# A distance kernel's VectorE two key tiles ahead of its copying, rows replaced engine by engine, key columns loaded per batch, and routing written out in pairs of tiles

**Trace summary.** One profiled execution on the slowest core, in us unless ns is written; L12 is line 12 of the kernel. 1 busy time (PEld: TensorE's weight loads), 2 busy tenths in 40 slices (PEclk: granted clock), 3 DMA queues, 4 the chain that ended last, 5 costly groups with the idle time before them and its releaser, 6 DMA issues. The chain is left out here.

```text
span 14977.5 us, 299919 instructions
## 1 busy us (share of the span) xinstructions
PE 13826.7 (92%) x102408; PEld 12328.9 (82%) x102408; DVE 12095.3 (81%) x15582; ACT 11562.9 (77%) x13844; POOL 8207.3 (55%) x5814
## 2 busy tenths in 40 slices
PE   8999679999999999999999999999999978897599
PEld 6878459998999998999999999998888867776366
DVE  3444679999999999999999999998888889666444
ACT  3322359999999999999999999999777778897222
POOL 0000369998999999999999999996000000000100
PEclk9999789999999999999999999999999999998699
DMA  2000432232223313313322332232000044001300
GB/s 97 17 32 15 131 116 83 73 89 89 77 78 98 108 38 105 102 46 104 96 84 72 88 92 79 74 99 79 20 24 19 19 188 188 24 24 31 93 30 24
DMA packets 1143018, 1102.91 MB, mean 74 GB/s; under 512 B 101312, under 2 KB 1020032, under 8 KB 1134032
## 3 DMA queue, kind: packets, MB, share of 16 engines
q1 hardware_dynamic: 1030576, 693.09, 16.1%
q10 hardware_dynamic: 56832, 226.50, 4.4%
q0 software_dynamic: 55200, 178.83, 3.8%
HBM read 709.81 MB, written 388.43 MB: 73 GB/s over the span
## 5 line engine op out<-in xcount | busy, mean ns | idle before, releaser
L1536 ACT ACTIVATE distances_diff<-distances_aq,distances_ks 128x1024 f32<-128x1024 f32 x7680 | 8005.7, 1155 | 396.2 <-DMA distances_aq<-rows 140.3
L1482 PE MATMUL distances_d_ps<-ident,distances_diff 128*128 128x128 f32 x61440 | 7278.1, 277 | 309.6 <-ACT distances_diff L1536 294.9
L1482 PEld LDWEIGHTS distances_d_ps<-ident,distances_diff 128*128 128x128 f32 x61440 | 6778.8, 142 | 741.9 <-ACT distances_diff L1536 671.9
L1429 POOL TENSOR_TENSOR distances_p_acc<-distances_p_acc,distances_p_max 128x1024 f32<-128x1024 f32 x2048 | 4885.1, 2385 | 49.1 <-POOL distances_p_acc L1429 0.9
L1585 DVE SCALAR_TENSOR_TENSOR distances_m_ps<-distances_bq,distances_ks,distances_m_ps 128x1024 f32<-128x1024 f32 x2560 | 3282.8, 1282 | 224.8 <-DMA distances_bq<-rows 223.1
L1585 DVE SCALAR_TENSOR_TENSOR distances_m_ps<-distances_fq,distances_ks,distances_m_ps 128x1024 f32<-128x1024 f32 x2560 | 3284.6, 1283 | 2.8
L1424 POOL TENSOR_SCALAR distances_p_max<-distances_pq,distances_pks 128x1024 f32<-128x1024 f32 x2048 | 2279.7, 1119 | 0.0
L873 DVE TENSOR_TENSOR l_t<-l_t_ps,l_t 128x512 fp32r<-128x512 f32 x1024 | 690.2, 687 | 350.7 <-ACT l_t L926 347.8
L399 PE MATMUL attend_o_ps<-attend_v,attend_t 128*128 128x256 f32 x4096 | 957.4, 379 | 0.0
L926 ACT CAST products_t<-products_t_ps 128x512 fp32r<-128x512 f32 x1024 | 596.1, 583 | 441.1 <-PE products_t_ps L775 368.9
L705 POOL DMA_DIRECT2D attended<-l_o x64 | 45.6, 712 | 1615.4 <-DVE l_o L895 1568.7
(11 more groups left out here) (192 smaller groups left out, 17659.9 us busy)
## 6 DMA issues: line engine op xcount, KB each, us to landing
dist<-distances_d SPq DMA_DIRECT2D x512, 512.0 KB, 3.4
distances_d<-dist SPq DMA_DIRECT2D x256, 512.0 KB, 4.9
l_s<-dist SPq DMA_DIRECT2D x32, 4096.0 KB, 12.1
distances_aq<-rows ACTq DMA_DIRECT2D x48, 2048.0 KB, 21.7
distances_fq<-rows ACTq DMA_DIRECT2D x16, 3072.0 KB, 16.6
distances_bq<-rows ACTq DMA_DIRECT2D x16, 3072.0 KB, 25.0
distances_pq<-rows POOLq DMA_DIRECT2D x16, 2560.0 KB, 11.8
parts<-project_sT POOLq DMA_DIRECT2D x64, 576.0 KB, 4.4
```

Source lines behind the costliest of these rows:

```text
L1429: pool.tensor_tensor(p_acc[:, u, :], p_acc[:, u, :], p_max[:, n % 3, :], ALU.add).then_inc(sum_done, 1)
L1482: mm = pe.matmul(d_ps[:, par, t * P:(t + 1) * P], src[:, t * P:(t + 1) * P], ident[:, :], is_transpose=True, start=start and t * P % BANK ...
L1536: act.activation(diff[:, (N_SCALAR * u + n) % TURN, :], aq_sb[:, n, :], ACT.Abs, bias=ks_sb[:, u, minus_k:minus_k + 1], scale=0.5).then_in ...
```

**Old kernel.**

| What | us |
|---|---|
| Time, median of three runs | 14974.42 |
| The profiled execution's own time | 14979.01 |
| Its span | 14977.5 |
| Busy in the span: PE / VectorE / ScalarE / GpSimd | 13826.7 / 12095.3 / 11562.9 / 8207.3 |
| First to last VectorE step of `distances` | 2052.7 to 10423.3 |
| ScalarE's Abs in `distances` (7680), busy / idle before | 8005.7 / 396.2 |
| First normalised tile in `route` to the last | 13785.7 to 14030.1 |

**Task.**

```python
B, N, E = 2, 4096, 64                      # as this kernel is fed
def _l1(q, k, v):
    d = jnp.sum(jnp.abs(q[:, :, None, :] - k[:, None, :, :]), axis=-1)
    return jnp.einsum('bnm,bme->bne', jax.nn.softmax(-d, axis=-1), v)
...
t = t + _L1_attn_ref(_ln_t(t), ...)
t = t + _L1_ffn_ref(_ln_t(t), ...)         # moe: tokens = _ln_t(t)
logits = tokens.astype(jnp.float32) @ router_w.astype(jnp.float32).T
probs = jax.nn.softmax(logits, axis=-1)
rw, re = jax.lax.top_k(probs, TOP_K)       # NUM_EXPERTS 8, TOP_K 2
```

**Modification.** In `distances`, each PSUM tile now gets `acc` of its own tile, and VectorE copies tile t out after it has computed tile t + 2 (`LEAD`), in place of tile t + 1. VectorE's rows are loaded by SyncE, in two parts of three rows for `fq` and for `bq`, each as soon as its last reader is done; ScalarE's queue loads only `aq`. The key columns of VectorE and ScalarE are loaded once a batch, and no longer once a tile (66 KB each time). ScalarE's and VectorE's instructions of a half pass are written out, without an inner loop. The two load routines and their places on SyncE's queue (`i` the query group, `h` the half pass, `u` the tile in a round of four):

```diff
+            def load_front(part, i, half):
+                n = SOME * part
+                sp.dma_start(fq_sb[:, n:n + SOME, :], rows_of(FRONT_AT[half] + n, SOME, i)
+                             ).then_inc(fq_in[part], 16)
+            def load_back(part, i, half):
+                n = SOME * part
+                sp.dma_start(bq_sb[:, n:n + SOME, :], rows_of(BACK_AT[half] + n, SOME, i)
+                             ).then_inc(bq_in[part], 16)
...
+                for b in back:
+                    sp.wait_ge(stored[b], 16 * (LOOP * h + (j if b < u else j - 1) + 2))
+                for b in reversed(back):
+                    sp.dma_start(d_sb[:, b, :, :], place(i, back[b], b)).then_inc(back_in[b], 16)
...
+                last_front = CHAIN0 + CHAIN * h + CHAIN - N_BACK - PERIOD
+                last_back = CHAIN0 + CHAIN * h + CHAIN - N_BACK
+                back = [{2: {0: 0, 1: 0}, 3: {2: 0}}, {0: {RING - 1: j}}]
                 for u in range(RING):
-                    back = (j if half else None) if u == 0 else (None if half else 0)
-                    leave(i, half, j, u, None if next_batch is None else (next_batch, 0), back)
-            for u in range(RING):
-                load_ks(0, 0, u)
+                    if after and u == 0:
+                        for part in range(2):
+                            sp.wait_ge(chain, last_front + 2 * SOME * (part + 1) - 1)
+                            load_front(part, *after)
+                    if after and u == 1:
+                        for part in range(2):
+                            sp.wait_ge(chain, last_back + SOME * (part + 1))
+                            load_back(part, *after)
```

TensorE's tile:

```diff
-                pe.wait_ge(d_copied, 1 + g)
...
+                pe.wait_ge(d_copied, EMPTY + g - 1)
                 for n in range(N_SCALAR):
                     if n == LATE:
-                        pe.wait_ge(chain, CHAIN0 + CHAIN * h + N_FRONT + PERIOD * (RING * j + u))
-                        turn(1 - u % 2, acc[:, 1 - u % 2, :], False, True).then_inc(d_ready, 1)
                         pe.wait_ge(sum_done, 1 + N_POOL * (g + 1))
                         turn(u % 2, p_acc[:, u, :], False, False).then_inc(p_turned, 1)
+                        pe.wait_ge(chain, CHAIN0 + CHAIN * h + N_FRONT + PERIOD * (RING * j + u)
+                                   + (N_BACK if last else PERIOD))
+                        turn(u % 2, acc[:, u % 2, :], False, False).then_inc(acc_turned, 1)
                     pe.wait_ge(abs_done, N_SCALAR * g + n + 1)
-                    turn(u % 2, diff[:, (N_SCALAR * u + n) % TURN, :], n == 0, False).then_inc(turned, 1)
...
+                    turn(u % 2, diff[:, (N_SCALAR * u + n) % TURN, :], n == 0, n == N_SCALAR - 1).then_inc(turned, 1)
```

ScalarE's tile:

```diff
                 for part, (first, end) in enumerate(PARTS):
-                    if fresh:
+                    if t == 0:
                         act.wait_ge(aq_in[part], 16 * (h + 1))
                     for n in range(first, end):
...
-                        act.wait_ge(turned, RING * N_SCALAR + N_SCALAR * g + n - TURN + 1)
-                        minus_k = E + SCALAR_AT[half] + n
-                        act.activation(diff[:, (N_SCALAR * u + n) % TURN, :], aq_sb[:, n, :], ACT.Abs,
-                                       bias=ks_sb[:, u, minus_k:minus_k + 1], scale=0.5).then_inc(abs_done, 1)
-                    if after:
+                        act.wait_ge(turned, TURNED0 + N_SCALAR * g + n - TURN + 1)
+                        act.activation(diff[:, (N_SCALAR * t + n) % TURN, :], aq_sb[:, n, :], ACT.Abs,
+                                       bias=aks_sb[:, half, t, n:n + 1], scale=0.5).then_inc(abs_done, 1)
+                    if after and t == TILES - 1:
                         act.wait_ge(abs_done, N_SCALAR * g + end)
                         load_part(part, *after)
-                        if part == 1:
-                            act.wait_ge(chain, CHAIN0 + CHAIN * (h + 1))
```

VectorE's steps and their order (removed lines left out; `front` and `back` are one step each of a chain that goes from tile to tile):

```diff
+            def front(h, half, t, n, before):
+                if t == 0 and n % SOME == 0:
+                    dve.wait_ge(fq_in[n // SOME], 16 * (h + 1))
+                m = m_ps[:, t % 2, :]
+                step(h, half, t, fq_sb[:, n, :], n, m if n else None, m, before)
+            def back(h, half, t, n, before):
+                if t == 0 and n % SOME == 0:
+                    dve.wait_ge(bq_in[n // SOME], 16 * (h + 1))
                 last = n == N_BACK - 1
                 if last:
+                    dve.wait_ge(acc_turned, TILES * h + t + 1)
+                step(h, half, t, bq_sb[:, n, :], N_FRONT + n, m_ps[:, t % 2, :],
+                     (acc if last else m_ps)[:, t % 2, :], before)
...
+            def take(i, half, t):
+                u = t % RING
+                h = 2 * i + half
+                dve.wait_ge(turned, TURNED0 + N_SCALAR * (TILES * h + t + 1))
                 to = d_sb[:, u, :, :]
                 if half == 0:
+                    dve.wait_ge(stored[u], 16 * (LOOP * h + t // RING + 1))
+                    dve.tensor_copy(to, d_ps[:, t % 2, :]).then_inc(d_copied, 1)
                 else:
+                    dve.wait_ge(back_in[u], 16 * (LOOP * i + t // RING + 2))
+                    dve.tensor_tensor(to, d_ps[:, t % 2, :], to, ALU.add).then_inc(d_copied, 1)
...
                 for n in range(N_FRONT):
+                    front(h, half, 0, n, n if n else -N_BACK)
+                take(*before, TILES - 1 - LEAD)
+                for t in range(TILES - 1):
+                    done = N_FRONT + PERIOD * t
+                    for n in range(N_FRONT):
+                        front(h, half, t + 1, n, done + 2 * n - 1 if n else done if t else 0)
+                        back(h, half, t, n, done + 2 * n)
+                    if t >= LEAD:
+                        take(i, half, t - LEAD)
+                    else:
+                        take(*before, TILES + t - LEAD)
```

In `route`, the loop over 32 rounds is written out; both tiles of a pair share one addition, one square root, one reciprocal, one copy and one store per tensor; inputs have four buffers in place of two, TensorE scores pair k - 1 after it has turned pair k, and VectorE adds and takes statistics of pair k + 1 before it normalises pair k (new lines only):

```diff
+            def root(k):
+                act.wait_ge(var_ready, 2 * k + 2)
+                if k >= 2:
+                    act.wait_ge(rstd_ready, k - 1)
+                act.activation(std[:, k % 2, :], mean_var[:, k % 2, :, 1], ACT.Sqrt, bias=eps[:, :]).then_inc(std_ready, 1)
...
+            def take_turned(k):
+                act.wait_ge(uT_ready, k + 1)
+                if k >= 2:
+                    act.wait_ge(l_ready, k - 1)
+                    act.wait_ge(uT_out[k % 2], 16 * (k // 2))
+                act.copy(uT_sb[:, k % 2, :, :, :], uT_ps[:, k % 2, :, :, :]).then_inc(uT_copied, 1)
...
+                dve.wait_ge(l_ready, k + 1)
+                dve.tensor_copy(logits[:, 2 * k:2 * k + 2, :], l_ps[:, k % 2, 0:2 * EXPERTS]).then_inc(l_copied, 1)
+            add(0)
+            statistics(0)
+            aggregate(0)
+            for k in range(NP):
+                more = k + 1 < NP
+                if more:
+                    add(k + 1)
+                invert(k)
+                if more:
+                    statistics(k + 1)
+                normalise(k)
+                if more:
+                    aggregate(k + 1)
```

More of the change, by code:

```diff
@@ L1308, in distances @@
     LATE = 6
+    LEAD = 2
     BIG = 3.4028234e38
@@ L1333, in distances @@
         aq_in = [a.sem(f"aq_in{n}") for n in range(len(PARTS))]
-        fq_in = a.sem("fq_in")
-        bq_in = a.sem("bq_in")
+        fq_in = a.pair("fq_in")
+        bq_in = a.pair("bq_in")
         pks_in = a.sem("pks_in")
-        ks_in = [a.sem(f"ks_in{u}") for u in range(RING)]
+        dks_in = a.pair("dks_in")
+        aks_in = a.pair("aks_in")
+        less_in = a.sem("less_in")
         preset = a.sem("preset")
@@ L1367, in place, with leave @@
+            def load_front(part, i, half):
[6 more added lines that the diff above has]
+                             ).then_inc(bq_in[part], 16)
             def place(i, j, u):
                 return out_tiles[:, bass.ds(i * QT, QT), bass.ds((RING * j + u) * P, P)]
-            def leave(i, half, j, u, next_ks, back):
+            def leave(i, half, j, u, back):
@@ L1382, in leave, with half_tiles @@
-                if back is not None:
-                    sp.dma_start(d_sb[:, b, :, :], place(i, back, b)).then_inc(back_in[b], 16)
-            def half_tiles(i, half, batch, next_batch):
+                for b in back:
+                    sp.wait_ge(stored[b], 16 * (LOOP * h + (j if b < u else j - 1) + 2))
+                for b in reversed(back):
+                    sp.dma_start(d_sb[:, b, :, :], place(i, back[b], b)).then_inc(back_in[b], 16)
+            def half_tiles(i, half, after):
+                h = 2 * i + half
@@ new lines, in half_tiles @@
+                    if after and u == 1:
+                        for part in range(2):
+                            sp.wait_ge(chain, last_back + SOME * (part + 1))
+                            load_back(part, *after)
+                    leave(i, half, j, u, back[half].get(u, {}))
+            for part in range(2):
+                load_front(part, 0, 0)
```

(125 more changed lines are left out.)

243 lines of the change are left out of this document (100 added, 143 removed).

**Estimate beforehand.** ScalarE, TensorE and VectorE were taken as busy throughout steady distances tiles, VectorE and DMA as bounding overlapped routing. 14974 - 305 (changeovers) - 110 (routing) = 14560 us, range 14450 to 14720 in 8 of 10 cases.

**After the run.** Change in run time: -1.3%.

The changed kernel takes 14776.42 us, the median of four runs (14773.8 to 14783.82), against 14974.76 us: 198 us less, a ratio of 0.9868 with a 95% interval of 0.9855 to 0.9881. The forecast was 14560 us, and 14450 to 14720 its range.

The account below looks back on a forecast made before the run.

Parts of the forecast that it names:

- Routing: In routing, overlapped pairs of tiles fall from 7.7 us to 4.2, bounded by VectorE and DMA near 3.6: 110 us less.
- What bounds a tile: In a steady stretch of distances, ScalarE's 15 Abs at 1.038 us take 15.57 us a tile; the change shortens none.
- What the changeovers lose: Distances takes 8410 us against 7972 for 512 steady tiles: 438 us lost, 27 for each of 16 half passes.
- Where a changeover's time was lost: Where rows are replaced, all 32 broadcast rows (16.8 MB, 52 us) are asked for almost together, DMA busy 0.94.
- ScalarE no longer issues VectorE's loads: At changeovers in distances, VectorE's row loads leave ScalarE; named among the gains, with no size of its own.
- What is left of one: Each changeover in distances falls from 27 us to about 8, so 16 x 19 = 305 us less.
- the one tile more of distance: VectorE, further from TensorE, has its 6.3 MB (20 us) asked for before ScalarE's 7.9 MB (24 us); transfers follow one another.
- the wait for the turned sum: In distances, VectorE's 87.8 us wait for a sum that TensorE turns only in the next tile goes.
- The rival to the other side: SyncE's distance stores and reloads queue behind VectorE's row loads; changeovers cost 42 us, total 15105; slower by over 0.2%: 0.04.

**Why the prediction was wrong in size, and right in direction.**

The main cause of the measured 198 us: at the end of a half pass VectorE's next rows are now asked for by SyncE, part by part, as soon as VectorE has read the old ones, and VectorE is done with those before ScalarE's last tile. ScalarE's queue no longer stands until VectorE is done, nor behind VectorE's loads, and the two engines' row transfers follow one another. A changeover (the end of one half pass and the start of the next) cost ScalarE 23.3 us and now costs 11.6, 176 us less over 15 of them; with the copying one tile behind it costs 10.8, and 27.4 if then VectorE's loads go back to ScalarE's queue, whole. Routing gave 70 more, and a slower start took 33 back. Direction and place were forecast rightly, the sum was not: 414 us were forecast.

**What bounds a tile.** Forecast: ScalarE's 15 Abs, 15.57 us, unchanged. Measured: 1.040 us per Abs before and 1.042 after, 15.60 and 15.63 us. This holds; the difference is 15 us over the stage, and its cause is open.

**What the changeovers lose.** The prediction took the 438 us between the stage's 8410 us and 512 steady tiles as the loss of 16 changeovers, 27 us each. This term was mis-sized. There are 15 changeovers at 23.3 us, 350 us. The rest was never theirs to give: 37 us before the first Abs, 24 in the first tiles, 14 after the last Abs, 15 from taking 1.038 us for an Abs that takes 1.040. Events near an edge have to be counted from the trace, not got by dividing a remainder.

**Where a changeover's time was lost.** The prediction laid it to 32 broadcast rows that are asked for almost together and land late. In the trace of before GpSimd's five had landed at every changeover before the first of the others were asked for, so 27 rows met, 14.2 MB. And from 2600 us on, ScalarE's waits for rows were 96.0 us of 324.7; 73.8 were waits for VectorE's last back step, ahead of the load that ScalarE had to ask for, and 120.4 its own load instructions (the last two of six held the queue for 2.2 and 3.7 us on average) and its outer loop's jumps. The rows' 96.0 us are gone but for 2.2, as forecast, and so are the 73.8; of the 120.4 there are 31.4 left. The prediction has this second part only in the words that ScalarE no longer issues VectorE's loads, without a price.

**What is left of one.** Forecast 8 us, measured 11.6: 305 us were expected from this term, 176 came. What took the place of the old waits is TensorE: ScalarE waits 105.5 us for it where it waited 34.5. In the changed kernel TensorE's outer loop jumps back after every half pass. At 11 of the 15 changeovers it then stands 7.1 us on average (77.6 together) with no instruction to run; at the other four ScalarE's own outer loop jumps back too, ScalarE stands 6.7 to 8.9 us, and TensorE waits for it. With TensorE's loop written out, the kernel took 14738.68 us, the changeover 8.9 us, and the hole at the 11 fell to 2.1 us; with ScalarE's row loads cut to four rows of 15 it fell to 3.9 us. So the hole is the jump's, and it is longer beside row transfers; that the code waits behind them is argued, not shown. The prediction looked for waits between engines and did not ask what the new loops do. The Trainium skill, page "Runtime: NRT & Kernel Launch", section "Instruction fetch mechanics", says that code is fetched in sequence by the sequencer's own DMA queue and that a taken branch to code outside the buffered window has to wait for a fetch, with a buffer of 2048 instructions for TensorE. By that rule the traces agree: the inner loop's jump back over 4 x 136 matmuls and as many weight loads, 1088 instructions, leaves 0.11 us between two matmul starts, while the outer one, over twice as many, costs 7.1 us. Another 3.3 us are ScalarE's own: in its last tile it stops four times for about 0.8 us to issue a load once its last result is written.

```profile
4661.41 4.29 ACT L1573 ACTIVATE distances_diff<-distances_aq,distances_aks 128x1024 f32<-128x1024 f32 x4 [0.67 <-PE distances_d_ps L1530]
4665.86 0.38 ACTq L1562 DMA_DIRECT2D distances_aq<-rows  x1
4666.35 4.28 ACT L1573 ACTIVATE distances_diff<-distances_aq,distances_aks 128x1024 f32<-128x1024 f32 x4 [0.66 <-ACT distances_diff L1573]
4670.79 0.38 ACTq L1562 DMA_DIRECT2D distances_aq<-rows  x1
```

Four Abs begin 4.94 us before the next four here, where 4 x 1.04 would be 4.17.

**Which part does it.** The prediction credited the one tile more of distance. This step failed. With the copying put back to one tile behind, the kernel took 14761.6 us and 10.8 us per changeover, no worse than 14776.42 and 11.6. What helps are other parts, and only together. Loads issued by SyncE, part by part, on the kernel before: 20.3 us. All the rest of the change with the old loads and the copying one tile behind: 27.4 us. Both: 10.8 us. Of the rest, the trace speaks for the sum turned in its own tile, with VectorE's copy taken out of the middle of the last tile: third to sixth back step of that tile took 14.4 us before, 14.7 with the new loads alone, and 4.0 with both, so VectorE is done with its rows before ScalarE's last tile, and the new loads ask for them at that moment. No run separates this from the key columns loaded once a batch and the written-out half passes. The forecast that the wait for the turned sum goes is true of the last tile only: over the stage VectorE's waits before its copies fell from 154.8 us to 114.5. With the distance of two tiles and the old loads the kernel took 15320.38 us, since VectorE's copy then sits behind steps whose rows ScalarE has not asked for yet.

**The start.** It was not in the sum. The key columns of a batch are loaded in pieces of 8, 48 and 60 bytes, and the smallest load, two columns of 32 tiles, 32 KB, kept SyncE's queue for 37.0 us, until all the rows in flight had landed; ScalarE began 33 us later than before. Put ahead of VectorE's rows it still took 37.95 us, because ScalarE's and GpSimd's row loads run beside it; ScalarE began 19 us earlier, but only 3 us were won at the end of the stage. For the second batch, behind the row loads, the same load took 4.32 us to issue and landed in 8.2. The Trainium skill, page "DMA: Bandwidth & Descriptors", section "Specifications", names 512 bytes as the least size of a transfer for line rate; the trace agrees, with 66 KB in pieces of 528 bytes landing in 3.2 us before the change and these 32 KB in 8.2. The 37 us are the row transfers' and not the piece size's.

**Routing.** Forecast 4.2 us a pair and 110 us less, measured 173 us over the pairs, 5.4 each, and 71 less (244 before). The order of VectorE's steps put the copy of a pair's scores behind TensorE's turn of the next pair, and VectorE waited 2.6 us in every pair. With the copy a pair later the pairs took 98 us. VectorE was then busy for 94.5 of them and DMA throughout, 3.1 us a pair: the forecast bound, VectorE and DMA at 3.6, was right in kind and a little high, but nothing in it checked that the new order reaches it.

**The rival to the other side** (SyncE's stores queued behind the row loads, 42 us per changeover) did not appear: a changeover costs 11.6 us.

**What to carry to other kernels.**

When several engines replace their inputs at one point, an engine's transfers stay out of the way of the next engine's only if it is ahead and if its loads are issued by a queue that is free when it is done; measure both together, since here the new loads alone gave 3 us per changeover, the rest alone lost 4, and both gave 12.5. Before laying a wait to slow transfers, look at the queue that asks for them: an engine that must wait for another one before it may ask stands still itself, here 73.8 us in the stage. A loop whose jump falls on a phase change pays it where the DMA is full: look at what the engine jumps over there. In a written-out pipeline, check for each engine that no step stands behind a result of the following round.

**What the runs showed that was not expected.**

- A jump back over a long loop body costs TensorE 7.1 us (mean of 11) with row transfers in flight and 3.9 with few; ScalarE's own outer loop costs it 6.7 to 8.9 us, four times in the stage.
- The last of six row loads on ScalarE's queue held it for 3.7 us on average, up to 6.6; the last of four takes 0.4.
- A load of 32 KB in 8-byte pieces kept SyncE's queue for 37 to 38 us while row loads were in flight on all queues, and for 4.3 us just after they had landed.
- A stage that was not edited, `products`, took 1659.4 us with the new loads alone and 1610.4 to 1612.5 us in the others. No run here says why.
